# Candidate banks of the second narrow attention, stack rows set by GpSimd, and the place of the first stack loads

**Profiler page.** How to read it: one execution, slowest core, us unless ns; L and a number is a source line. 1 busy time by engine, 2 the same in 40 slices (tenths; PEclk the granted TensorE clock), 3 DMA queues, 4 the chain that set the end, 5 groups by cost and what they waited for, 6 DMA issues and landing times. The chain is left out here.

```text
span 1254.5 us, 24064 instructions
## 1 busy us (share of the span) xinstructions
PE 1074.2 (86%) x8434; PEld 613.2 (49%) x8434; DVE 857.4 (68%) x1606; ACT 619.8 (49%) x945; POOL 484.6 (39%) x432
## 2 busy tenths in 40 slices
PE   3879999987689997855658989999878999999995
PEld 1513333333223334453435457777746666666664
DVE  6779999917757747687646579999886466544442
ACT  4218888872145564425442468888631244333221
POOL 4169999100481000105540038885003144344432
PEclk9959999995789997987868999999988999999998
DMA  6452111100611100000001525554010255322223
GB/s 203 165 141 72 46 54 45 36 10 27 183 46 43 42 25 1 1 1 1 1 1 52 182 77 156 164 157 122 2 35 18 68 113 113 79 43 40 44 37 59
DMA packets 55873, 84.77 MB, mean 68 GB/s; under 512 B 10257, under 2 KB 37905, under 8 KB 55505
## 3 DMA queue, kind: packets, MB, share of 16 engines
q1 hardware_dynamic: 43280, 54.36, 14.0%
q0 software_dynamic: 12496, 29.10, 10.1%
HBM read 55.40 MB, written 22.71 MB: 62 GB/s over the span
## 5 line engine op out<-in xcount | busy, mean ns | idle before, releaser
L1552 DVE TENSOR_REDUCE part_max<-psum 128x1 f32<-128x512 f32 x256 | 161.0, 684 | 14.7 <-PE psum L1431 11.1
L1526 ACT ACTIVATE probs<-psum,mask_bias 128x1024 f32<-128x1024 f32 x128 | 141.7, 1114 | 37.4 <-PE psum L1440 36.6
L2641 POOL DMA_INDIRECT sums_dram<-weighted_rows,rows_of x39 | 61.8, 1586 | 155.3 <-DVE weighted_rows L2852 151.6
L1141 DVE TENSOR_REDUCE neg_max<-psum 128x1 f32<-128x512 f32 x128 | 84.0, 688 | 34.6 <-PE psum L1033 33.3
L1431 PE MATMUL psum<-k_stacks,q_stacks 49*128 49x512 f16 x256 | 91.3, 417 | 8.7 <-PEq L860 6.5
L1440 PE MATMUL psum<-q_stacks,k_stacks 50*128 50x512 f16 x256 | 91.9, 393 | 1.3 <-ACT probs L1526 1.2
L2777 ACT ACTIVATE hidden_hi<-psum 128x640 f16<-128x640 f32 x47 | 33.1, 704 | 120.4 <-PE psum L2695 120.4
L2839 DVE TENSOR_TENSOR prod<-psum,silu 128x682 f32<-128x682 f32 x47 | 40.8, 869 | 69.1 <-ACT silu L2795 65.9
L189 PE MATMUL psum<-experts,slot_x_hi 128*128 x234 | 83.1, 355 | 2.4 <-issue 2.4
L1792 ACT ACTIVATE xt_hi<-psum 128x512 f16<-128x512 f32 x128 | 70.3, 595 | 29.1 <-PE psum L1754 28.9
L1463 PE MATMUL psum<-probs,v_buf 128*32 128x256 f32 x1024 | 82.3, 394 | 1.0 <-ACT probs L1526 0.6
(11 more groups left out here) (457 smaller groups left out, 2934.3 us busy)
## 6 DMA issues: line engine op xcount, KB each, us to landing
z<-in_moe POOLq DMA_DIRECT2D x18, 512.0 KB, 4.2
z<-in_moe SPq DMA_DIRECT2D x9, 512.0 KB, 3.5
k_scr<-k_t_hi SPq DMA_DIRECT2D x16, 256.0 KB
v_buf<-values SPq DMA_DIRECT2D x16, 256.0 KB, 2.4
k_buf<-k_scr SPq DMA_DIRECT2D x32, 128.0 KB, 3.0
k_scr<-k_t_lo SPq DMA_DIRECT2D x12, 256.0 KB
k_stacks<-k_scr SPq DMA_DIRECT2D x32, 96.0 KB
z<-in_moe POOLq DMA_DIRECT2D x6, 468.0 KB, 3.9
```

What stands on the lines that cost most here:

```text
L1141: dve.tensor_reduce(neg_max[:, r % 2, h, t:t + 1], candidate_bank(v, h), AX.X, ALU.max, negate=True).then_inc(m.maxed.sem, 1)
L1526: act.activation(probs[:, u % 4, :, :], score_banks(u), ACT.Exp, bias=bias, scale=scale).then_inc(m.probs.sem, 1)
L1552: dve.tensor_reduce(part_max[:, r % 2, h, t, c:c + 1], candidate_bank(v, h), AX.X, ALU.max).then_inc(m.maxed.sem, 1)
```

**Starting point.**

| what | value |
|---|---|
| median of 3 runs | 1260.75 us (1258.15 to 1261.41) |
| profiled execution, its own time | 1256.56 us |
| its span | 1254.5 us |
| granted TensorE clock over the span | 0.923 |
| TensorE busy | 1074.2 us (86%) |
| VectorE busy | 857.4 us (68%) |
| ScalarE busy | 619.8 us (49%) |
| GpSimd busy | 484.6 us (39%) |
| TensorE busy, 60 to 70 us | 3.17 us of 10 |
| granted clock, 70 to 80 us and 80 to 100 us | 0.50 and 0.64 |
| granted clock, 330 to 354 us and from 362 us on | 0.50 and 1.00 |

**Computes.**

```python
def mha(x, ctx, mask, qw, qb, kw, kb, vw, vb):        # 16 heads of width 16, D = 256
    q, k, v = split_heads(x @ qw + qb), split_heads(ctx @ kw + kb), split_heads(ctx @ vw + vb)
    scores = einsum('bqhd,bkhd->bhqk', q, k) / 4 + mask
    return einsum('bhqk,bkhd->bqhd', softmax(scores), v)
# x: 2 x 512 tokens, ctx: 2 x 1024 tokens. Layer 0, on a layer norm of x:
ca = mha(h, ctx, mask, ...)      # the first attention: 1024 keys
h  = layernorm(ca @ co_w + h)
sa = mha(h, h, None, ...)        # the second attention: 512 keys
h  = layernorm(sa @ so_w + h)
# then a GELU network, an FP4 gated network, and layer 1: attention with 8 heads of width 64,
# and a mixture of experts
```

**Change tried.**

`narrow_attention` uses bank 4 for the first head's candidates and bank 5 for the second's, and bank 7 for the turned heads and the shift row side by side; its loop begins one step earlier (`start = 3`) and runs 3 times where it ran 2 times. GpSimd instead of VectorE sets the constant rows of the key stacks. The mask's two stores and the first stores of queries and of keys count on a semaphore of their own, and SyncE issues the 24 first stack loads when these have landed, ahead of the other stores of the keys. `paired_attention` keeps the ring.

```diff
@@ class TransposedJob
-        self.transfers = n_out * B * len(order)
+        self.first_apart = first_apart
+        self.transfers = (n_out * B - first_apart) * len(order)
...
+        signal = m.first_stored if self.first_apart and first == 0 else m.stored
         for place, part in enumerate(self.order):
...
-              .then_inc(m.stored.sem, 16)
+              .then_inc(signal.sem, 16)
@@ class Projections
-    def store(self, sp):
+    def store(self, sp, between=None):
         for g, (job, i) in enumerate(self.groups):
             job.store(self.m, sp, i, g + 1)
+            if between is not None:
+                between(sp, job, i)
@@ class Prologue
         pool.tensor_copy(self.ident16, self.ident).then_inc(m.initial.sem, 1)
+        pool.wait_ge(m.initial.sem, m.initial.at(1))
+        stacks.set_key_rows(pool)
+        pool.wait_ge(m.constants.sem, m.constants.at(4))
...
                 mask_store(sp)
-                self.run.store(sp)
-                sp.wait_ge(m.stored.sem, m.stored.at(16 * B + self.run.transfers()))
-                stacks.load_first(sp)
+                keys = self.run.jobs[1]
+                def load_stacks(sp, job, i):
+                    if job is keys and i == keys.per_entry // BANK:
+                        sp.wait_ge(m.first_stored.sem, m.first_stored.at(16 * (B + 6)))
+                        stacks.load_first(sp)
+                self.run.store(sp, load_stacks)
+                sp.wait_ge(m.stored.sem, m.stored.at(self.run.transfers()))
...
             def _(dve):
-                stacks.set_key_rows(dve)
                 self.on_vector(dve)
@@ class BankRing
-        self.spare = -(2 * tiles + 2) % len(self.banks)
-        self.per_round = 2 * tiles + 2 + self.spare
+        self.per_round = 2 * tiles + 2
+        assert self.per_round % len(self.banks) == 0
...
-            [("row", 0)] * ((k + self.lead) % self.tiles == 1) + [("spare", 0)] * (self.spare * (j == 2))
+            [("row", 0)] * ((k + self.lead) % self.tiles == 1)
@@ def narrow_attention
-    start = 4
+    start = 3
     loops = (units - start - lead) // body
-    ring = BankRing(tiles, lead)
...
-        def candidate_bank(v, h):
-            return m.psum[:, ring.bank(v - lead, ("candidates", h)), :]
+        def candidate_bank(h):
+            return m.psum[:, 4 + h, :]
+        turned = m.psum[:, 7, 0:QT * 64]
+        row_view = m.psum[0:2 * QT, 7, QT * 64:QT * 64 + P]
...
-                wait_for_bank(pe, base, base_round, v - lead, ("candidates", h))
-                pe.matmul(candidate_bank(v, h), q_buf[0:shift_at, r % bufs, t * P:(t + 1) * P],
+                if not isinstance(base, int) or base + v >= 1:
+                    pe.wait_ge(m.maxed.sem, m.maxed.at(base * 2 + (2 * v + h - 1)))
+                pe.matmul(candidate_bank(h), q_buf[0:shift_at, r % bufs, t * P:(t + 1) * P],
...
-                wait_for_bank(pe, base, base_round, k, ("turned", 0))
+                rows = base_round + (r + lag + 1)
+                if not isinstance(rows, int) or rows <= rounds:
+                    pe.wait_ge(m.row_copied.sem, m.row_copied.at(rows))
+                else:
+                    pe.wait_ge(m.finished.sem, m.finished.at(base_round + r))
...
-                wait_for_bank(pe, base, base_round, k, ("row", 0))
+                if not isinstance(base, int) or base_round + r > lag:
+                    pe.wait_ge(m.finished.sem, m.finished.at(base_round + (r - lag)))
+                elif base_round + r >= 1:
+                    pe.wait_ge(m.row_copied.sem, m.row_copied.at(base_round + r))
@@ class Prologue, the caller
-        TransposedJob(wq, x_views, q_t, KC, T, c["cq_b"], (0, 1, 0), q0_scr),
-        TransposedJob(wk, c_t, k_t, KC, B * NCTX, c["ck_b"], (0, 0, 1), k0_scr),
+        TransposedJob(wq, x_views, q_t, KC, T, c["cq_b"], (0, 1, 0), q0_scr, first_apart=True),
+        TransposedJob(wk, c_t, k_t, KC, B * NCTX, c["ck_b"], (0, 0, 1), k0_scr, first_apart=True),
```

More of the change, by code:

```diff
@@ L101, in __init__ @@
         self.stored = signal("stored")
+        self.first_stored = signal("first_stored")
         self.products = signal("products")
@@ L390, with __init__ @@
 class TransposedJob:
-    def __init__(self, w, x, out, n_out, n_tok, bias, order, scratch, factor=1.0, ready=None):
+    def __init__(self, w, x, out, n_out, n_tok, bias, order, scratch, factor=1.0, ready=None,
+                 first_apart=False):
         self.w, self.x, self.out, self.bias, self.factor = w, x, out, bias, factor
@@ L745, in on_scalar, with on_pool @@
         act.activation(self.tanh_g, self.tanh_g, ACT.Tanh)
-    def on_pool(self, pool):
+    def on_pool(self, pool, stacks):
         m = self.m
@@ L889, in _ @@
                 stacks.set_query_rows(pool)
-                self.on_pool(pool)
+                self.on_pool(pool, stacks)
         self.run.close()
-        m.stored.close(16 * B)
+        m.first_stored.close(16 * (B + 6))
         m.x_loaded[0].close(32)
@@ L972, in narrow_attention @@
     lead = tiles + 9
+    lag = lead // tiles
     masked = mask_rows is not None
@@ L998, in score_banks, with candidates @@
             return m.psum[:, 2 * (u % 2):2 * (u % 2) + 2, :]
-        def candidate_bank(v, h):
-            return m.psum[:, ring.bank(v - lead, ("candidates", h)), :]
[L1003 to L1021, removed]
+        def candidate_bank(h):
+            return m.psum[:, 4 + h, :]
+        turned = m.psum[:, 7, 0:QT * 64]
+        row_view = m.psum[0:2 * QT, 7, QT * 64:QT * 64 + P]
         def has(base, u):
             return not isinstance(base, int) or 0 <= base + u < units
-        def candidates(pe, base, base_round, v, h):
+        def candidates(pe, base, v, h):
             if has(base, v):
@@ L1060, in pe_step @@
                            signal.at(0) + (base_round // bufs + (r // bufs + 1)) * (16 * loads))
-            candidates(pe, base, base_round, v, 0)
+            candidates(pe, base, v, 0)
             if k % 2 == 1 and has(base, k):
@@ L1080, in pe_step @@
                 ins.then_inc(m.weighted.sem, 2)
-            candidates(pe, base, base_round, v, 1)
+            candidates(pe, base, v, 1)
             if k % tiles == 1 and has(base, k - tiles):
@@ L1085, in pe_step @@
                 pe.wait_ge(m.drawn.sem, m.drawn.at(base_round + (r + 1)))
-                wait_for_bank(pe, base, base_round, k, ("turned", 0))
-                turned = turned_heads(k)
+                rows = base_round + (r + lag + 1)
[3 more added lines that the diff above has]
+                    pe.wait_ge(m.finished.sem, m.finished.at(base_round + r))
                 for t in range(QT):
@@ L1095, in pe_step @@
                 pe.wait_ge(m.negated.sem, m.negated.at(base_round + (r + 1)))
-                wait_for_bank(pe, base, base_round, k, ("row", 0))
-                pe.matmul(row_view(k), neg_max[:, r % 2, :, :].rearrange("p h t -> p (h t)"), ident,
+                if not isinstance(base, int) or base_round + r > lag:
+                    pe.wait_ge(m.finished.sem, m.finished.at(base_round + (r - lag)))
+                elif base_round + r >= 1:
+                    pe.wait_ge(m.row_copied.sem, m.row_copied.at(base_round + r))
+                pe.matmul(row_view, neg_max[:, r % 2, :, :].rearrange("p h t -> p (h t)"), ident,
                           start=True, stop=True).then_inc(m.row_made.sem, 1)
@@ L1126, in act_step @@
                 act.wait_ge(m.row_made.sem, m.row_made.at(base_round + (r + 1)))
-                act.activation(shift_row[:, r % 2, :], row_view(k), ACT.Copy).then_inc(m.row_copied.sem, 1)
+                act.activation(shift_row[:, r % 2, :], row_view, ACT.Copy).then_inc(m.row_copied.sem, 1)
         def dve_step(dve, base, base_round, k):
@@ L1137, in dve_step @@
                     if halves > 1:
-                        dve.tensor_reduce(part_max[:, r % 2, h, t, c:c + 1], candidate_bank(v, h), AX.X,
+                        dve.tensor_reduce(part_max[:, r % 2, h, t, c:c + 1], candidate_bank(h), AX.X,
                                           ALU.max).then_inc(m.maxed.sem, 1)
                     else:
-                        dve.tensor_reduce(neg_max[:, r % 2, h, t:t + 1], candidate_bank(v, h), AX.X,
+                        dve.tensor_reduce(neg_max[:, r % 2, h, t:t + 1], candidate_bank(h), AX.X,
                                           ALU.max, negate=True).then_inc(m.maxed.sem, 1)
@@ L1154, in dve_step @@
                 dve.wait_ge(m.turned.sem, m.turned.at(base_round + (r + 1)))
-                view = turned_heads(k).rearrange("p (t h w) -> p t h w", t=QT, h=2)
+                view = turned.rearrange("p (t h w) -> p t h w", t=QT, h=2)
                 m.vchain.step(dve, dve.reciprocal(recip[:, :, :], view[:, :, :, HEAD_W]))
@@ L1315, in set_query_rows, with set_key_rows @@
             pool.memset(self.q[at:at + 32, :, :], 1.0).then_inc(self.m.constants.sem, 1)
-    def set_key_rows(self, dve):
+    def set_key_rows(self, pool):
         for at in (32, 96):
```

(10 more changed lines are left out.)

**Forecast.** The prediction took waits in the prologue, its hand-over to the paired attention and the narrow attention as what could be removed. 3.3 + 5.5 + 4.2 = 13.0 us, so 1248 us, range 1241 to 1255.

**After the run.** The edit saved 1.1% of the run time.

| what | before | changed |
|---|---|---|
| median, first comparison | 1261.08 us (4 runs, 1258.15 to 1262.25) | 1243.49 us (4 runs, 1241.58 to 1250.69) |
| ratio, first comparison | 1 | 0.9888 (95%: 0.9855 to 0.9922) |
| median, second comparison | 1255.77 us (13 runs) | 1244.72 us (4 runs, 1243.45 to 1247.12) |
| ratio, second comparison | 1 | 0.9925 (95%: 0.9902 to 0.9948) |
| span of the profiled execution | 1254.5 us | 1240.1 us, its own time 1241.83 us |

The change makes the kernel faster. The ratios with their intervals amount to 14 us (10 to 18) and 9 us (7 to 12); the medians alone lie 17.6 and 11.1 us apart, because a ratio here is not the quotient of the two medians. The stages that the change touches account for 10.3 us in the traces.

The account below looks back on a forecast made before the run.

Parts of the forecast that it names:

- the key rows: Prologue: with GpSimd setting these rows, the layer norm's statistics begin near 7 us instead of 10.70 us; 3.3 us gained.
- the loads: Hand-over to the paired attention: stack loads issued behind their own six stores let it start 0.6 us behind the last projection; 5.5 us.
- the banks: Narrow attention: two fixed candidate banks instead of a ring of three save 0.35 us a round, over 12 rounds 4.2 us.
- The forecast's way to the other side: Nine stores behind 24 loads land after the projections; two banks add 0.7 us waiting a round: 1266 us; slower 0.04.
- The two waits of about 0.3 us: Narrow attention, each round: two such waits are left with two banks, where there were about 0.96 us in all.
- the mask columns: Prologue: issued at 6.09 us, they land 10.2 us later, near 16.3 us, so the chain cannot gain all of the earlier start.
- The other stages should keep their lengths: Stages outside the prologue, its hand-over to the paired attention and the narrow attention were to take as long as before.

**Why the prediction was right in its total and wrong in one term.**

The time fell inside the range, 1243.5 us for the forecast 1248 (1241 to 1255), and on the side that was forecast. The sum was 3.3 us for the key rows, 5.5 us for the loads and 4.2 us for the banks, 13.0 us; the three stages gave 0.7 + 5.6 + 4.0 = 10.3 us. Two of the three mechanisms were right. That the whole came out near the sum, 14 us in the first comparison, is luck in part: stages with the same code gave 4.0 us in that trace and covered the 2.6 us that the key rows fell short. A second comparison gave 9 us.

**The main cause is the wait before the first attention.** It was said that the first 24 stack loads (queries, keys and mask rows, laid out for TensorE), issued only when all stores had landed, hold SyncE, which issues them, and with it the end of the prologue, and that behind their own six stores they and the remaining stores would run under the scales and the projections: 5.5 us. The idle time of TensorE at that point fell from 6.47 to 0.86 us, 5.6 us, and the attention's first candidates came 6.3 us earlier (61.9 for 68.2 us). With the loads alone put back behind all stores they began at 67.6 us again, and TensorE waited 8.17 us. This is the largest of the three steps, 5.6 of 10.3 us. The whole time does not show it by itself: the kernel with the loads put back took 1248.1 us, by its ratio 5 us more than the changed kernel in one comparison and no more than in the other (0.9924 for 0.9888 and 0.9925). The issues came 3 to 4 us later than forecast (43.8 to 53.3 us for "40 to 50"), since from the issue of the last of the six stores to the first load 3.9 us passed, but SyncE had issued the late stores by 58.5 us, and 3.0 us from issue to landing still end before the last value was out of PSUM at 61.5 us. That margin is thin: in a second trace of the changed kernel the last value was out at 60.0 us, and TensorE waited 2.12 us until 61.65 us, about when the late stores had landed. The forecast's way to the other side, the nine late stores landing after the projections, thus came true in small there.

**The narrow attention gave what was forecast.** The ring's two spare places put one candidate a round behind the reduction just before it, a wait of 0.73 us; with two fixed banks the round went from 7.83 to 7.54 us, 0.29 us for the forecast 0.35, and first to last scores from 117.9 to 113.9 us, 4.0 us for the 4.2 forecast. The two waits of about 0.3 us that were forecast to remain are there: one candidate pair takes 0.90 us for 0.59, and the candidate that waited 0.73 us comes 0.59 us sooner. With the ring alone put back first to last scores took 117.7 us and the wait of 0.73 us was there again; with the two banks alone they took 114.9 us. Six traces with two banks lie between 112.3 and 114.9 us and the two with the ring at 117.7 and 117.9, so the gain is shown, and its size lies between 2.8 and 5.6 us. That two banks for the candidates do better than a ring of three follows from the order of the ring: in it, the extra bank goes to the shift row, the turned heads and the spare places. The loop that begins one step earlier came with the banks in every kernel and was not tried by itself.

**The step that failed is the one on the key rows.** It took for granted that work given to GpSimd runs beside VectorE at no cost to it: the statistics would begin near 7 us and 3.3 us would be left at the first projection. They began at 5.75 us, but the two additions of epsilon to the variance, 0.17 us each on 128 x 4 elements, were held until a memset of GpSimd ended, 2.71 and 3.07 us; the first projection began 0.7 us earlier, not 3.3. With GpSimd's memsets moved to 29.4 us, and nothing else changed, they took 0.17 us and the first projection began at 21.1 us, 3.6 us before that of the kernel before. The kernel with the later memsets was also the fastest of all, 1238.2 us, though its trace, the slowest of its five runs, does not show where the whole gain lies. So the chain had the room that the forecast saw, and the bound that it named, the mask columns landing near 16.3 us, was the right one: VectorE waited for them until 16.31 us. The Trainium skill, "SBUF — State Buffer", section "Who interferes with whom", has the rule: VectorE shares a pair of ports with GpSimd, `tensor_scalar` can enter a mode that takes the shared pair, and the one that comes second is blocked for the other's whole instruction. The trace agrees: the held operations end within 0.03 us of the memsets' ends (10.32 and 10.29 us, 13.88 and 13.85 us).

The kernel before showed the same hold already, beside another operation of GpSimd:

```profile
21.21 1.16 POOL L758 TENSOR_TENSOR cq_w_lo<-values,cq_w_hi 128x512 f16<-128x512 f32 x1 [14.49 <-ACT cq_w_hi L715]
21.67 0.71 DVE L813 TENSOR_SCALAR mask_diagonal<-ident,mask_top 2x2 f32<-2x2 f32 x1
...
23.39 1.08 DVE L822 TENSOR_SCALAR mask_coarse<-mask_columns 128x16 f16<-128x16 f32 x1
...
24.53 0.27 PE L677 MATMUL psum<-ident,mask_coarse 128*16 128x128 f16 x1 [1.51 <-DVE mask_coarse L822]
```

An operation on 2 x 2 elements took 0.71 us and ended at 22.38 us, where GpSimd's ended at 22.37; the next, on 128 x 16, took 1.08 us and ended at 24.47 us, where GpSimd's next operation, of 2.13 us from 22.32 us on, ended. TensorE waited 1.51 us for it, and the first projection begins 0.2 us behind the row at 24.53. Both stand unchanged in the changed kernel (0.78 and 1.15 us). At 0.17 us each they would free up to 1.4 us, an estimate from these rows; it was not tried.

**"The other stages should keep their lengths" was wrong in both directions.** With the same code and the same counts the stretch between the narrow and the wide attention took 261.4 to 266.7 us in eight traces of seven kernels, and the mixture 297.1 to 302.9 us. In the first, the granted clock goes with it: 0.83 where it is long (266.7 us, with the ring put back), 0.86 where it is short (261.6 us, changed kernel). Two traces of the changed kernel alone differ by 0.2 us in the first and by 1.5 us in the mixture. Stages with the same code gave the first trace of the changed kernel 4.0 us net on top of the 10.3 us, and a second comparison of the same two kernels gave 9 us in place of 14. The part of the gain beyond 10.3 us is thus not shown to come from the change, and why the mixture varies at a clock of 0.99 is open.

**What was gained early was partly lost.** The key rows set later gained 2.9 us more at the first projection and only 0.7 us at the first candidates. About 1.1 us were gone before the value projections, since more matmuls of the query projections ran at the slower pace (13 steps of 0.43 us against 8, then 0.22 us), and 1.1 us went in the value projections, where the clock stood at 0.50 for longer. TensorE stands idle for 3.87 or 3.88 us ahead of them in every one of these kernels; in three of the six traces with the loads or the key rows moved the clock then fell to 0.50, and in three it stayed at 1.00. The two traces of the changed kernel are one of each. What decides it is not shown. The Trainium skill, "TensorE: Matmul & The Clock Gate", part 1, "The HAM clock gate (the "warmup" mystery)", describes a gate that sets the clock by how busy the array has been; the traces agree so far as the clock fell from 1.00 to 0.50 behind an idle stretch in these three.

**What to carry to other kernels.**

A block ends when its last queue is through, so look at what SyncE issues at the end of a block: two dozen issues of 0.4 us are 9 us, and if their data were ready long ago they belong where the queue has nothing to do. Count the landing of the last transfer too where the block waits for it. Before moving a memset to GpSimd, look at what VectorE does meanwhile: short operations can be held for the length of the memset, and a later place may cost nothing, as it did here. A short operation that lasts many times its usual length and ends with another engine's is the sign to look for, and it can be in the trace already. Count a ring's spare places and ask for each use which earlier use frees its bank: a third bank does not help the use that ends up behind its direct predecessor.

**What the runs showed of the hardware that was not expected.**

Memsets of GpSimd that only write held `TENSOR_SCALAR` on VectorE until they ended (2.71 and 3.07 us for 0.17 us). Beside the first of them the statistics' next operation, `BATCH_NORM_STATS2`, took 1.75 us for 1.41 and ended at 10.33 us, where the hold ended; it stood behind the held operation in VectorE's order, so it is not shown that it needs the port itself. The same memsets, run from 29 to 36 us in another kernel, did not lengthen `SCALAR_TENSOR_TENSOR` from PSUM, which took 0.75 us as elsewhere.

The granted clock can differ between two executions of one kernel in a stretch that begins 0.2 us apart: behind the same idle stretch the first trace of the changed kernel had 0.64 and 0.51 from 52 to 56 us, the second 1.00. Two further kernels with the changed prologue, with the ring or the loads put back, had 1.00 there too, and the two with the key rows placed differently had 6 to 8 us at or near the lower level. Over the stages with the same code such differences are as large as the change under study (261.4 to 266.7 us in one of them), so a change of 1% is judged stage by stage and not by one total.
